# A deep-cross network's interaction layers: layer 0 in six full chunks and one of 64 rows beside layer 1's half slot

### Which function is being tuned?

```python
B, F, D = 2048, 39, 16                      # examples, features, width of an embedding
e = stack([tbl_f[ids[:, f]] for f in range(39)], axis=1)            # (B, F, D)
def layer(h, h0, W, b):
    z = einsum('bhd,bmd->bhmd', h, h0).reshape(B, -1, D)            # all pairs of rows
    return relu(einsum('oc,bcd->bod', W, z) + b)
y0 = layer(e, e, W0, b0)                    # W0: 128 x 39*39
hidden, direct0 = y0[:, :64], y0[:, 64:]
direct1 = layer(hidden, e, W1, b1)          # W1: 128 x 64*39
h = concatenate([concatenate([direct0, direct1], 1).sum(-1), dense_ctx], 1)
y = relu(relu(h @ Wt1 + bt1) @ Wt2 + bt2) @ Wt3
```

### What was edited?

Layer 0's 780 pairs are laid out over six chunks of 128 rows and one of rows 64 to 127 (`LEFT_SLOT`). The half slot of layer 1 (rows 0 to 63) moves to slot 9 (step `JOINT`), and its step takes the next tile's left chunk into the free 64 rows of the same buffer of `z`: three products on VectorE, and one more matmul with rows 64 to 127 on TensorE, straight behind that of the half slot. Tile 0's left chunk is still a step by itself. A loop has 13 steps instead of 14. The tables of slots, runs and preparation are moved to match; `AT_ONCE`, `NZ` and `LAG` are not changed.

```diff
@@ -17,38 +17,43 @@
 K0 = THIRDS * F
 C0, C1 = 7, 20
 COPIES = 5
-ROTATIONS = [0] + list(range(18, 0, -3)) + list(range(16, 0, -3)) + list(range(17, 0, -3)) + [C1 - 1]
-HALF_SLOT = C1 - 1
+ROTATIONS = [0] + list(range(18, 0, -3)) + [17, 14] + list(range(19, 0, -3)) + [11, 8, 5, 2]
+HALF_SLOT, LEFT_SLOT = ROTATIONS.index(19), ROTATIONS.index(18)
 assert sorted(ROTATIONS) == list(range(C1)) and set(ROTATIONS[:C0]) == set(range(0, 3 * C0, 3))
 S0, S1 = (C0 + 1) // 2, C1 // 2
-RUNS = [(1, 4), (4, 7), (7, 10), (10, 13), (13, 16), (16, 19), (19, 20)]
-FIRST_ORDER = [(1, i) for i in range(4)] + [(0, i) for i in range(S0)] + [(1, i) for i in range(4, S1)]
-ORDER = [(0, 0), (0, 1), (1, 0), (1, 1), (0, 2), (0, 3)] + [(1, i) for i in range(2, S1)]
+CHUNKS0 = [(0, 2), (3, 4), (5, 6), (LEFT_SLOT,)]
+JOINT = HALF_SLOT // 2
+assert HALF_SLOT % 2 == 1 and sorted(sum(CHUNKS0, ())) == list(range(C0))
+RUNS = [(1, 4), (4, 7), (7, 9), (9, 12), (12, 16), (16, 20)]
+FIRST_ORDER = [(1, i) for i in range(4)] + [(0, i) for i in range(S0 - 1)] + [(1, i) for i in range(4, S1)]
+ORDER = [(0, 0), (0, 1), (1, 0), (1, 1), (0, 2), (1, JOINT)] + [(1, i) for i in range(2, S1) if i != JOINT]
 LAST_ORDER = [(1, i) for i in range(S1)]
 NZ, NREP, NEP, LAG = 8, 2, 3, 2
-PREPARE = {1: ((0, 0), (0, 1), (0, 2), (0, LAG + 1)), 2: ((0, 11), (0, 12), (0, 13), (0, 13)),
+PREPARE = {1: ((0, 0), (0, 1), (0, 2), (0, LAG + 1)), 2: ((0, 10), (0, 11), (0, 12), (0, 12)),
            3: ((1, 5), (1, 6), (1, 7), (1, 7)), 4: ((2, 4), (2, 5), (2, 6), (2, 7)),
-           5: ((3, 3), (3, 4), (3, 5), (3, 5)), 6: ((3, 10), (3, 11), (3, 12), (3, 13))}
-PREPARE.update({k: ((k - 3, 11), (k - 3, 12), (k - 3, 13), (k - 3, 10)) for k in range(7, NT)})
+           5: ((3, 3), (3, 4), (3, 5), (3, 5)), 6: ((3, 9), (3, 10), (3, 11), (3, 12))}
+PREPARE.update({k: ((k - 3, 10), (k - 3, 11), (k - 3, 12), (k - 3, 9)) for k in range(7, NT)})
 AT_ONCE = 2 * PER_GROUP - 2
-SUM_AT = 9
+SUM_AT = 8
 KEEP_UP = [2, 2, 2]
 LATE_STEP = 8
 MLP_ROWS = [(0, 5 * BT), (5 * BT, B)]
-MLP_T, MLP_AT, MLP_LEAD = 6, [4, 8, 12], 2
+MLP_T, MLP_AT, MLP_LEAD = 6, [4, 7, 11], 2
 def part_row(f, n):
@@ -69,15 +74,33 @@
 def bent(p):
-    return (p - STRIDE * (THIRDS - 1 - p // F)) % F
+    r, q = p % F, p // F
+    if r <= 10 and q == 1:
+        return (r + FREE[r]) % F
+    return (r - STRIDE * ({0: 2, 1: 0, 2: 1, 3: 0}[q])) % F
+FREE = [18, 18, 12, 12, 12, 18, 18, 18, 12, 0, 0]
 def chunks(layer, i):
-    return [c for c in (2 * i, 2 * i + 1) if c < (C1 if layer else C0)]
-def runs_of(layer, i):
-    return [j for j, (lo, hi) in enumerate(RUNS) if any(lo <= s < hi for s in chunks(layer, i))]
+    return (2 * i, 2 * i + 1) if layer else CHUNKS0[i]
+def rows_of(layer, s):
+    if layer:
+        return slice(0, H1) if s == HALF_SLOT else slice(0, 128)
+    return slice(H1, 128) if s == LEFT_SLOT else slice(0, 128)
+def joint(n, order):
+    t, layer, i = order[n]
+    return layer == 1 and i == JOINT and t < NT - 1
 def steps_of(t):
@@ -94,6 +117,11 @@
 def in_psum(t, layer, i):
     return t == 0 or (t in (1, 2) and layer == 0) or (t in (2, 3) and layer == 1 and i >= LATE_STEP)
+def left_alone(t):
+    return in_psum(t, 0, S0 - 1) and not in_psum(t - 1, 1, JOINT)
 def by_dma(t, j):
@@ -114,6 +142,8 @@
         for p, (layer, i) in enumerate(steps_of(t)):
             if in_psum(t + 1 - layer, layer, i):
                 users.append(("step", n))
+            if (layer, i) == (1, JOINT) and left_alone(t + 1):
+                users.append(("left", t + 1))
             n += 1
             users += [("base", k) for k in prepared_in(t, p, 3)]
             if t == MLP_T and p in MLP_AT:
@@ -127,6 +157,7 @@
     ALU, ACT = mybir.AluOpType, mybir.ActivationFunctionType
     order = schedule()
     number = {step: n for n, step in enumerate(order)}
+    number.update({(t + 1, 0, S0 - 1): number[(t, 1, JOINT)] for t in range(NT - 1)})
     psum_rank = {n: k for k, n in enumerate(n for n, step in enumerate(order) if in_psum(*step))}
     users = psum_users()
     turn = {user: k for k, user in enumerate(users)}
@@ -140,7 +171,7 @@
             return ctx.enter_context(nc.semaphore(name))
         selb = sb("selb", [128, 128], bf16)
-        sels = sb("sels", [128, C1, 128], bf16)
+        sels = sb("sels", [128, C1 + 2, 128], bf16)
         w0s = sb("w0s", [128, C0, L0], f32)
         w0q = sb("w0q", [128, C0, L0], f32)
         w1s = sb("w1s", [128, C1, L1], f32)
@@ -230,6 +261,7 @@
         copied = [sem(f"copied{k}") for k in range(2)]
         run_sems = [[sem(f"rots_in{lo}_{k}") for k in range(2)] for lo, _ in RUNS]
         rep_done = sem("rep_done")
+        left_done = sem("left_done")
         z_made = sem("z_made")
         w_done = sem("w_done")
         y0_out = sem("y0_out")
@@ -286,7 +318,7 @@
                         continue
                     if t >= 3:
-                        sp.wait_ge(z_made, number[(t - 2, 1, (hi - 1) // 2)] + 1)
+                        sp.wait_ge(z_made, max(number[(t - 2, 1, s // 2)] for s in range(lo, hi)) + 1)
                     src = bass.AP(tensor=copies.tensor, offset=(t * COPIES * F + first_copy_row(lo)) * COLS,
                                   ap=[[COLS, 128], [6 * COLS, hi - lo], [1, COLS]])
                     sp.dma_start(rot(t, lo, hi), src).then_inc(rots_in(t, j)[0], 16)
@@ -323,9 +355,9 @@
                 if k >= 0:
                     what, n = users[k]
-                    made = {"step": z_made, "base": base_made,
+                    made = {"step": z_made, "base": base_made, "left": z_made,
                             "mlp 0": h1_made, "mlp 1": h2_made, "mlp 2": s_made}[what]
-                    pe.wait_ge(made, n + 1)
+                    pe.wait_ge(made, (number[(n, 0, S0 - 1)] if what == "left" else n) + 1)
                 return slot(user)
             def replicate_base(t):
@@ -338,13 +370,26 @@
             def replicate(n):
                 t, layer, i = order[n]
                 to = take_slot(("step", n))
-                for c, s in enumerate(chunks(layer, i)):
-                    last = nc.tensor.matmul(to[:, c, :], sels[:, s, :], ep[:, t % NEP, :], start=True, stop=True)
+                if joint(n, order):
+                    nc.tensor.matmul(to[:, 0, :], sels[:, HALF_SLOT - 1, :], ep[:, t % NEP, :], start=True, stop=True)
+                    nc.tensor.matmul(to[:, 1, :], sels[:, C1, :], ep[:, t % NEP, :], start=True, stop=False)
+                    last = nc.tensor.matmul(to[:, 1, :], sels[:, C1 + 1, :], ep[:, (t + 1) % NEP, :],
+                                            start=False, stop=True)
+                else:
+                    for c, s in enumerate(chunks(layer, i)):
+                        last = nc.tensor.matmul(to[:, c, :], sels[:, s, :], ep[:, t % NEP, :], start=True, stop=True)
                 last.then_inc(rep_done, 1)
+            def replicate_left(t):
+                to = take_slot(("left", t))
+                nc.tensor.matmul(to[:, 0, :], sels[:, LEFT_SLOT, :], ep[:, t % NEP, :], start=True, stop=True)\
+                    .then_inc(left_done, 1)
             def products(n):
                 t, layer, i = order[n]
                 first_step, final = i == 0, i == (S1 if layer else S0) - 1
+                last_slot = chunks(layer, i)[-1]
                 if first_step and layer == 0 and t:
                     pe.wait_ge(y0_out, 3 * t)
@@ -352,11 +397,17 @@
                     pe.wait_ge(y1_out, t - 1)
                 pe.wait_ge(z_made, n + 1)
                 for c, s in enumerate(chunks(layer, i)):
-                    r = (H1 if s == HALF_SLOT else 128) if layer else K0
-                    weights = w1s[0:r, s, :] if layer else w0s[0:r, s, :]
-                    last = nc.tensor.matmul(acc(t, layer), weights, z[0:r, n % NZ, c, :], start=first_step and c == 0,
-                                            stop=final and c == len(chunks(layer, i)) - 1)
+                    rows = rows_of(layer, s)
+                    weights = (w1s if layer else w0s)[rows, s, :]
+                    last = nc.tensor.matmul(acc(t, layer), weights, z[rows, n % NZ, c, :], start=first_step and c == 0,
+                                            stop=final and s == last_slot)
+                if joint(n, order):
+                    last = left_matmul(n, 1)
                 last.then_inc(w_done, 1)
+            def left_matmul(n, c):
+                return nc.tensor.matmul(acc(0, 0), w0s[H1:128, LEFT_SLOT, :], z[H1:128, n % NZ, c, :],
+                                        start=False, stop=True)
             def mlp_first(run):
                 pe.wait_ge(mlp_in, 16 * MLPS)
@@ -440,6 +491,8 @@
                 for p, (layer, i) in enumerate(steps_of(t)):
                     if in_psum(t + 1 - layer, layer, i):
                         replicate(n)
+                    if (layer, i) == (1, JOINT) and left_alone(t + 1):
+                        replicate_left(t + 1)
                     if n - LAG >= S0:
```

(50 more changed lines are left out.)

### What did one profiled run look like?

How to read it: one execution, slowest core, us unless ns; L and a number is a source line. 1 busy time by engine, 2 the same in 40 slices (tenths; PEclk the granted TensorE clock), 3 DMA queues, 4 the chain that set the end, 5 groups by cost and what they waited for, 6 DMA issues and landing times.

```text
span 245.5 us, 1701 instructions; the slowest of 8 cores (241.4 to 245.5 us)
## 1 busy us (share of the span) xinstructions
PE 218.5 (89%) x567; PEld 95.8 (39%) x567; DVE 156.0 (64%) x154; ACT 44.1 (18%) x79; POOL 93.0 (38%) x84
## 2 busy tenths in 40 slices
PE   0004969999999999899999999999999999999996
PEld 0000324444344434244344434444444466434444
DVE  3104427656838981698894799986976665777010
ACT  2003042022111501140215020411020124010012
POOL 3777446444745796487888370000000000000000
DMA  6911800499538979957986997994995000000000
GB/s 163 290 49 32 158 6 4 92 279 326 199 70 188 331 200 243 317 162 209 320 302 145 277 373 246 268 341 181 321 280 212 0 0 3 0 0 0 0 0 0
DMA packets 23609, 40.43 MB, mean 165 GB/s; under 512 B 3610, under 2 KB 5516, under 8 KB 23473
## 3 DMA queue, kind: packets, MB, share of 16 engines
q1 hardware_dynamic: 17588, 35.04, 44.0%
q10 hardware_dynamic: 3453, 4.63, 6.2%
q0 software_dynamic: 2560, 0.66, 5.3%
HBM read 37.53 MB, written 2.80 MB: 164 GB/s over the span
## 4 chain that ended last, share of the span: by engine, by line
PE 63%; DMA 4%; DVE 2%; POOL 2%; issue 2%; ACT 0%; DVEq 0%
PE ps L357 57%; DMA rows<-tables,idx 4%; POOL rows L315 2%; DVE z L626 2%; PE ps L342 1%; PE ps L394 1%; PE ps L378 1%; PE ps L421 1%; PE ps L334 1%; PE ps L387 0%; PE ps L335 0%; PE ps L406 0%; PE ps L416 0%; DVE ep L644 0%; PE ps L400 0%
## 5 line engine op out<-in xcount | busy, mean ns | idle before, releaser
L357 PE MATMUL ps<-z,w1s 128*128 128x512 f32 (+1 forms) x320 | 144.5, 596 | 0.0
L315 POOL DMA_INDIRECT rows<-tables,idx x80 | 92.8, 1160 | 53.1 <-DVE z L626 30.2
L626 DVE TENSOR_TENSOR z<-rots,y 128x1024 f32<-128x1024 f32 x66 | 78.2, 1218 | 15.8 <-PE ps L357 15.7
L357 PEld LDWEIGHTS ps<-z,w1s 128*128 128x128 f32 (+1 forms) x320 | 59.5, 189 | 73.4 <-issue 69.5
L357 PE MATMUL ps<-z,w0s 117*128 117x512 f32 x112 | 52.7, 610 | 1.0 <-DVE z L626 1.0
L357 PEld LDWEIGHTS ps<-z,w0s 117*128 117x128 f32 x112 | 21.7, 196 | 26.7 <-issue 23.0
L626 DVE TENSOR_TENSOR z<-ps,y 128x1024 f32<-128x1024 f32 x14 | 17.1, 1218 | 17.3 <-PE ps L342 9.4
L626 DVE TENSOR_TENSOR z<-rots 117x1024 f32<-117x1024 f32 (+1 forms) x20 | 21.2, 1082 | 6.8 <-issue 4.9
L334 PE MATMUL ps<-ep,selb 128*128 128x512 bf16 x8 | 3.2, 404 | 21.6 <-DVE ep L644 21.5
L626 DVE TENSOR_TENSOR z<-ps,rots 117x1024 f32<-117x1024 f32 (+1 forms) x12 | 12.9, 1088 | 10.6 <-issue 4.0
L342 PE MATMUL ps<-ep,sels 128*128 128x512 bf16 x49 | 16.2, 414 | 2.5 <-DVE z L626 2.2
(11 more groups left out here) (42 smaller groups left out, 44.6 us busy)
## 6 DMA issues: line engine op xcount, KB each, us to landing
rots<-copies SPq DMA_DIRECT2D x40, 768.0 KB, 10.4
copies<-rots ACTq DMA_DIRECT2D x7, 234.0 KB
w1s<-w_all SPq DMA_DIRECT2D x1, 1280.0 KB, 11.0
rows<-tables,idx POOLq DMA_INDIRECT x80, 5.6
rots<-copies SPq DMA_DIRECT2D x5, 256.0 KB, 12.2
copies<-rots ACTq DMA_DIRECT2D x7, 156.0 KB
sels<-sel_slots ACTq DMA_DIRECT2D x1, 640.0 KB, 8.5
top<-wt ACTq DMA_DIRECT2D x1, 512.0 KB
```

The costliest lines, as they stand in the source:

```text
L315: pool.indirect_dma_start(rows[:, t, j * D:(j + 1) * D], None, tables, bass.IndirectOffsetOnAxis(ap=idx[:, at:at + 1], axis=0))\
L357: last = nc.tensor.matmul(acc(t, layer), weights, z[0:r, n % NZ, c, :], start=first_step and c == 0, stop=final and c == len(chunks(layer, ...
L626: nc.vector.tensor_tensor(z[0:r, n % NZ, 0:w, :], operand, factor.unsqueeze(1).to_broadcast([r, w, COLS]), ALU.mult).then_inc(z_made, 1)
```

### What were the times without the change?

| what | value |
|---|---|
| time, median of 3 | 246.87 us (246.81 to 247.05) |
| the profiled execution | 247.38 us, span of its slowest core 245.5 us |
| spans of the eight cores | 241.4 to 245.5 us, granted TensorE clock 1.0 on all |
| PE, matmul | 218.5 us busy (89%), 567 instructions |
| PEld, weight load | 95.8 us (39%), overlaps PE |
| DVE | 156.0 us (64%), 154 instructions |
| ACT / POOL | 44.1 us (18%) / 93.0 us (38%) |
| products of layer 1, PE | 320 records, 144.5 us |
| products of layer 0, PE | 112 records, 52.7 us |
| DMA | 40.43 MB, mean 165 GB/s |

### What was predicted before the run?

TensorE was taken to bound the kernel from about 22 us to the end: 246.87 us, less 3.0 for the pairs, plus 1.3 for the later gathers, gave 245.2 us, between 243.2 and 247.9 us.

### What happened to the run time?

Run time went up by 5.9%.

The change made the kernel slower: 261.38 us (median of 4, 261.01 to 262.11) against 246.96 us for the kernel before in the same comparison, a ratio of 1.0588 (95% interval 1.0564 to 1.0612). The profiled execution took 261.13 us; its slowest core, 5, spans 259.3 us, 13.8 us more than the slowest of before (245.5 us).

A forecast was written before the change was run, and what follows sets the result against it.

The forecast's parts named there:

- the last gather of tiles 4, 5 and 6: GpSimd's row gathers in the 13-step loop: claimed released one, two and three steps later against their use.
- VectorE's lead: VectorE's products ahead of TensorE near tile 4: claimed 5 to 6 us, covering nearly all of VectorE's late-row waits.
- waits of 3 and 4 us of VectorE's: VectorE waiting for rounded parts at 119.55 and 130.42 us: claimed to grow from 0.67 and 0.37 us.
- The pair: Half slot and left chunk on TensorE: one record of each overlaps, saving 0.43 us on seven pairs, 3.0 us.
- 0.86 us whatever its rows: TensorE's f32 chunks: each claimed to cost two records 0.43 us apart, for any number of rows.
- VectorE's work and the replicates: VectorE loses a step but gets three instructions of about 0.69 us, gaining nothing; replicates as many as before.
- The price put on the gathers: Later gathers making VectorE and TensorE wait: claimed to take 1.3 us off the gain.
- The slower way that was given: Row groups in series, late gathers of tiles 5 and 6 stopping TensorE 1 to 2 us: 248.2 us; slower 0.25.

### Why was the prediction wrong?

The prediction was 245.2 us, 1.7 us faster; the kernel took 261.4 us, 14.4 us slower.

**The main cause is the later release of the gathers.** GpSimd gathers the rows of a tile's examples in ten instructions, and each is released by the step of the loop 18 gathers back. A loop has 13 steps instead of 14, so each loop that lies between moves the release one step towards the place where the rows are needed, and TensorE then stands where it needs the transposed rows `ep` of a later tile (its base replicate). With nothing but that put into the kernel before, it took 262.4 us (ratio 1.0597, 1.0555 to 1.0639), as slow as with the whole change; with the gathers of tiles 3 to 7 released in the kernel after where the old layout released them, it took 245.8 and 247.3 us.

**That the gathers come later was seen; by how much and at which tile it hurts was not.** The prediction had the last gather of tiles 4, 5 and 6 released one, two and three steps later against its use. Counted in the programs the distance shrinks by two, three and four (5 to 3, 8 to 5 and 5 to 1 steps), by five at tile 7 (10 to 5), and by one already at tiles 2 and 3 (4 to 3, 2 to 1), which it left out. Tile 3's last gather moves from step 3 of the loop to step 4, and that is a product whose operand TensorE must first replicate in PSUM: in the profile after it runs from 70.45 to 71.7 us, while the product ahead of it ended at 65.1 us. GpSimd was free at 68.4 us and started the gather at 71.95 instead of 69.03 us; then it landed in 8.8 us instead of 5.4. VectorE needed it after one more step and TensorE stood 7.5 us. At tiles 4, 5 and 6, which the prediction named, VectorE waited 0, 2.2 and 2.4 us for its rows on the slowest core and TensorE never for `ep`; at tile 7, which it didn't name, VectorE waited 4.9 and TensorE 6.3 us. So the steps that are left don't tell the wait by themselves: tile 6 has one, as tile 3 has.

**VectorE's lead was taken to cover TensorE.** The prediction had waits of 3 and 4 us of VectorE's vanish under a lead of 5 to 6 us that it has over TensorE. The lead is in products, but TensorE works in the order of its program, and the matmuls that spread tile 7's rows stand ahead of three steps of ready products (12 records, 5.2 us). It waited there 6.3 us. With these matmuls alone moved three steps later the wait was 1.7 us and the kernel took 254.7 us, 6.7 us less than 261.4.

**The clock was not in the sum.** Behind waits of 2.0, 7.5 and 6.3 us the granted clock stood at half (1.2 GHz) for some microseconds: 20 records took 11.05 us instead of 8.94, four took 3.62 instead of 1.88. With the third stretch that is 6.7 us on the slowest core, nearly half as much as the waits.

**The pair: direction right, size wrong.** Layer 1's chunk of rows 0 to 63 (the half slot) and layer 0's of rows 64 to 127 (the left chunk) stand side by side on TensorE, two records each. The prediction took one record of the two to overlap, 0.43 us a tile, 3.0 us in all. Both overlap, and the left chunk is free: the stretch around the half slot takes 2.53 us before and 2.54 us after with a chunk more in it, so 0.86 us a tile, 6.0 us in all. A chunk also isn't 0.86 us whatever its rows, as the prediction had it: the half slot between wider ones cost 1.24 us before. With the two matmuls kept apart by a full one the kernel, the gathers of tiles 3 to 7 released as in the old layout, took 251.4 us instead of about 246.5. The Trainium skill, "TensorE: Matmul & The Clock Gate", Part 3, has it that matmuls in different row groups run at the same time. This trace agrees: their weight loads start together at 140.04 us and again at 140.15 us, and the second matmul adds nothing to the 2.53 us.

**VectorE's work and the replicates** were taken as unchanged, and are: busy 157.1 us against 156.0.

**The price put on the gathers**, 1.3 us, was thus the step that failed: TensorE waited 15.5 us longer for transposed rows than before, and 6.7 us of half clock came on top; with the gathers of tiles 3 to 7 released as in the old layout the wait is 3.9 us longer than before and the half clock is gone. The slower way that was given, 248.2 us, had them cost 1 to 2 us and the row groups run in series, and was wrong on both.

**Where the pairs' gain goes even then:** with the gathers of tiles 3 to 7 back at their old release points TensorE still waits 4.2 us for transposed rows and 2.0 us for a product on the slowest core, where before it waited 0.3 and 1.0. Half of the 4.2, 2.2 us at tile 2, is the same cause once more: tile 2's last gather has three steps instead of four, which that run left so. Wherever tile 2 had its four steps the wait was 0.31 us on all eight cores, in the kernel before and with the late release points put into it; and in the changed kernel with every gather released three steps earlier still it was 0.31 us too. That earlier release left the waits of 0.64 us at tile 3 and 1.3 us at tile 7 as they were, so they come from something else in the new layout; what, was not tested. Six of its eight cores spanned 238.3 to 241.4 us against 241.4 to 245.5 before, but two others lost 5 us at the start, and the kernel took 248.8 us: the pairs' gain was seen on cores, not yet in the time of the kernel.

### What carries over to other kernels?

Where one engine's progress is the clock for another's prefetch, count the distance from release to need again, in microseconds, whenever a loop gets fewer or longer steps, for every tile, and first where a step waits for another engine. A gather that starts later can also land slower: tile 3's took 8.8 instead of 5.4 us. A lead in finished products covers a late input only if the consumer's program has those products ahead of the instruction that needs the input. A wait of TensorE can bring a stretch of half clock behind it, and then its price is both: 1.3, 2.9 and 2.5 us came behind waits of 2.0, 7.5 and 6.3 us here.

### What did the runs show of the hardware?

- A change between 128-row and 64-row weights costs time. Full loads follow each other 0.43 us apart and lie under the matmul ahead; at each change of width the load starts only after the stream (0.95 us from 89.97 to 90.92 us, where two records are 0.86). A lone 64-row chunk between full ones took 1.05 us for two records and left 0.1 us more behind it, so with 64 rows it cost 1.24 us, more than the 0.86 of one with 128. The Trainium skill, "TensorE: Matmul & The Clock Gate", Part 3, has two sentences on this: one lists loads as overlapping matmuls in flight only where the row group differs, the other also lets a load be pulled ahead that goes to the background weight buffer. Here 128-row loads lie under 128-row matmuls, so the measurement decides against the first and fits the second; it is at the change of width that they don't.
- An f32 matmul leaves two records, and of two such matmuls in the two row groups the first records ran together and then the second ones, although the program has the first matmul wholly ahead of the second (loads at 140.04 and 140.04, then at 140.15 and 140.15 us).
- A gather kept GpSimd 0.94 us, but 1.97 to 2.00 us in some stretches, as at 85.6 to 92.1 us before, while VectorE multiplied two operands from SBUF without a gap (82.15 to 91.31 us); from 92.43 us, with VectorE idle, 0.94 again. On the slowest core after the change the 47 gathers beside no such product took 0.94 us in the median and the 12 wholly under one 1.68. The cause was not tested. So a release that comes late can meet a slower GpSimd: the last seven gathers of tile 7 began at 147.96 us after the change and the last started at 159.87.
